# Bias rows loaded whole on the first queue, a longer warm-up, and another order on ScalarE

### Which function is being tuned?

```python
# x: (16, 512, 256), 16 heads of 16
def _kernel_exp(x):
    return jnp.exp(x - jnp.max(x, axis=-1, keepdims=True))
q_kern = _kernel_exp(q)            # q = x @ Wq.T + bq, by head
k_kern = _kernel_exp(k)            # k = x @ Wk.T + bk
kv = jnp.einsum('bhsd,bhse->bhde', k_kern, v)
k_sum = jnp.sum(k_kern, axis=2)
denom = jnp.einsum('bhqd,bhd->bhq', q_kern, k_sum) + 1e-06
y = jnp.einsum('bhqd,bhde->bhqe', q_kern, kv) / denom[..., None]
attn = y @ Wo.T + bo
x = layernorm(x + attn)
def _quantize(W):
    gamma = jnp.mean(jnp.abs(W))
    return jnp.clip(jnp.round(W / (gamma + EPS)), -1.0, 1.0)
h = relu(x @ _quantize(W1).T + b1)
x = layernorm(x + h @ _quantize(W2).T + b2)
```

### Which lines change?

The bias rows of query and key come from memory as 128 equal rows (256 KB where it was 2 KB), third on SyncE's queue, and so do the two bias rows of the later stages, which were spread by the transfer itself. The column constants and these later rows also move from ScalarE's queue to SyncE's. The spreading product and the copy of its result go, with their waits; TensorE runs 8 warm-up products where it ran 5. On ScalarE, all four exponentials of batch 0 and the first of batch 1 stand ahead of further items as the diff shows.

```diff
--- before.py
+++ after.py
@@ -18,7 +18,7 @@
 Q_EPS = 1e-5
 ROUND = 12582912.0
 DEN_EPS = 1e-6
-WARM_UP = 5
+WARM_UP = 8
 
 
 def attention_ffn_block(nc, x, bqk, lead, x_rest, x_second, w1_t, w2_t, wvo_t, consts, bo_b2, out):
@@ -51,7 +51,6 @@
         w2 = sb("w2", [P, NF, D])
         w1q = sb("w1q", [P, ND, F], F32R)
         w2q = sb("w2q", [P, NF, D], F32R)
-        bqk_row = sb("bqk_row", [1, 2 * D])
         bqk_rows = sb("bqk_rows", [P, 2 * D])
         bo_b2_rows = sb("bo_b2_rows", [P, 2, D])
         const_cols = sb("const_cols", [P, P + HEADS + ND + NF])
@@ -100,7 +99,7 @@
 
         ps = ctx.enter_context(nc.psum_tensor("ps", [P, 8, 512], F32))
 
-        WARM, BIAS = 6, 7
+        WARM = 6
         QK = [(0, 1, 2, 3), (4, 5, 6, 7)]
         G = (0, 4)
         KV = (1, 5)
@@ -121,8 +120,6 @@
         s_x1b2 = [sem(f"s_x1b2{b}") for b in range(NB)]
         s_out = sem("s_out")
         const_set = sem("const_set")
-        bias_done = sem("bias_done")
-        bias_ready = sem("bias_ready")
         w_abs = sem("w_abs")
         w_total = sem("w_total")
         w_scaled = sem("w_scaled")
@@ -207,12 +204,15 @@
 
             for c in range(ND):
                 load(lead_sb[:, c, :], lead[:, c, :], s_lead[c])
+            load(bqk_rows[:, :], bqk, s_w["bqk"])
             load(xt_rest[:, :, :], x_rest, s_xt_rest)
             load(xt_second[:, :, :], x_second, s_xt_second)
             load(w1[:, 0, :], w1_t[:, 0, :], s_w["w1_0"])
             load(xs[0][:, :, :], x[0].rearrange("(p j) c -> p j c", j=NJ), s_x[0])
             load(w1[:, 1, :], w1_t[:, 1, :], s_w["w1_1"])
+            load(const_cols[:, :], consts, s_w["consts"])
             load(wvo[:, :, :, :], wvo_t, s_w["wvo"])
+            load(bo_b2_rows[:, :, :], bo_b2, s_w["bo_b2"])
             for half in range(2):
                 rows = slice(half * NF // 2, (half + 1) * NF // 2)
                 load(w2[:, rows, :], w2_t[:, rows, :], s_w[f"w2_{half}"])
@@ -241,8 +241,6 @@
                 return xt_rest[:, c, (j - NJ // 2) * P:(j - NJ // 2 + 1) * P]
 
             def qk_part(b, j, c):
-                if b == 1 and j == NJ - 1 and c == 0:
-                    pe.wait_ge(bias_ready, 1)
                 part = mm(ps[:, QK[b][j], :], x_cols(b, j, c), lead_sb[:, c, 0:2 * D], c == 0, c == ND - 1)
                 if c == ND - 1:
                     part.then_inc(qk_done, 1)
@@ -359,10 +357,6 @@
             pe.wait_ge(const_set, 1)
             for _ in range(WARM_UP):
                 mm(ps[:, WARM, 0:P], ones[:, :], ones[:, :], True, True)
-
-
-            pe.wait_ge(s_w["bqk"], 16)
-            mm(ps[:, BIAS, :], ones[0:1, :], bqk_row[:, :], True, True).then_inc(bias_done, 1)
 
             for c in range(ND):
                 pe.wait_ge(s_lead[c], 16)
@@ -412,9 +406,6 @@
 
         @block.scalar
         def _(act):
-            act.dma_start(bqk_row[:, :], bqk).then_inc(s_w["bqk"], 16)
-            act.dma_start(const_cols[:, :], consts).then_inc(s_w["consts"], 16)
-            act.dma_start(bo_b2_rows[:, :, :].rearrange("p a d -> p (a d)"), bo_b2.to_broadcast([P, 2 * D])).then_inc(s_w["bo_b2"], 16)
 
             def exp_tile(b, j):
                 act.wait_ge(qk_shift, NJ * b + j + 1)
@@ -491,17 +482,13 @@
                 nc.scalar.activation(xs[b][:, j, :], xs[b][:, j, :], ACT.Identity, scale=rstd2[b][:, j:j + 1],
                                      bias=shift2[b][:, j:j + 1]).then_inc(res_ready, 1)
 
-            act.wait_ge(bias_done, 1)
-            nc.scalar.copy(bqk_rows[:, :], ps[:, BIAS, :]).then_inc(bias_ready, 1)
-            exp_tile(0, 0)
-            exp_tile(0, 1)
+            for j in range(NJ):
+                exp_tile(0, j)
             sums(0, 0)
-            exp_tile(0, 2)
-            exp_tile(0, 3)
+            exp_tile(1, 0)
+            k_sum_out(0)
+            exp_tile(1, 1)
             sums(0, 1)
-            exp_tile(1, 0)
-            exp_tile(1, 1)
-            k_sum_out(0)
             exp_tile(1, 2)
             sums(1, 0)
             exp_tile(1, 3)
@@ -663,7 +650,7 @@
                 nc.vector.tensor_scalar(xs[b][:, j, :], xs[b][:, j, :], mv2[b][:, j, 0:1], rstd2[b][:, j:j + 1],
                                         ALU.subtract, ALU.mult).then_inc(last_ready, 1)
 
-            dve.wait_ge(bias_ready, 1)
+            dve.wait_ge(s_w["bqk"], 16)
             for j in range(NJ):
                 qk_tile(0, j)
             for j in range(NJ - 1):
@@ -832,7 +819,6 @@
     nb, s, d = x.shape
     f = a["L0_ffn_b1"].shape[0]
     nj = s // P
-    row = lambda v: v.reshape(1, -1)
     split = lambda w: w.T.reshape(-1, P, w.shape[0]).transpose(1, 0, 2)
     heads_of = np.arange(P)[:, None] // (d // HEADS) == np.arange(P // (d // HEADS))[None, :]
 
@@ -843,10 +829,10 @@
         "wvo_t": np.stack([split(a["L0_attn_Wv"]), split(a["L0_attn_Wo"])], axis=1),
         "consts": np.concatenate([np.eye(P), np.tile(heads_of, (1, d // P)), a["L0_attn_bv"].reshape(d // P, P).T,
                                   a["L0_ffn_b1"].reshape(f // P, P).T], axis=1).astype(np.float32),
-        "bo_b2": row(np.concatenate([a["L0_attn_bo"], a["L0_ffn_b2"]])),
+        "bo_b2": np.tile(np.stack([a["L0_attn_bo"], a["L0_ffn_b2"]]), (P, 1, 1)),
     }
     shared = {n: np.ascontiguousarray(v) for n, v in shared.items()}
-    bqk = row(np.concatenate([a["L0_attn_bq"], a["L0_attn_bk"]]))
+    bqk = np.tile(np.concatenate([a["L0_attn_bq"], a["L0_attn_bk"]]), (P, 1))
 
     per = nb // NCORES
     x_t = x.reshape(nb, P, nj, d).transpose(0, 3, 2, 1).reshape(nb, d // P, P, s).transpose(0, 2, 1, 3)
```

### What does the profiler show before the change?

How to read it: one execution, slowest core, us unless ns; L and a number is a source line. 1 busy time by engine, 2 the same in 40 slices (tenths; PEclk the granted TensorE clock), 3 DMA queues, 4 the chain that set the end, 5 groups by cost and what they waited for, 6 DMA issues and landing times.

```text
span 92.1 us, 1095 instructions; the slowest of 8 cores (89.3 to 92.1 us)
## 1 busy us (share of the span) xinstructions
PE 79.2 (86%) x368; PEld 60.5 (66%) x368; DVE 56.1 (61%) x114; ACT 47.1 (51%) x77; POOL 38.4 (42%) x54
## 2 busy tenths in 40 slices
PE   5899999997999999997979995299859999989900
PEld 5623444434789799876847883199758788979900
DVE  0000098875899917996773679920754469996460
ACT  0420005585809969988746996200120999705220
POOL 2000038979449286004171535800480355525530
PEclk9999999999999999999999999855699999999995
DMA  1987899999400960930007800000009600001531
GB/s 17 275 166 134 150 208 173 354 420 345 182 4 0 138 97 6 175 47 4 0 0 109 123 0 0 0 7 0 0 4 137 91 0 0 0 7 75 217 107 57
DMA packets 4712, 8.81 MB, mean 96 GB/s; under 512 B 353, under 2 KB 3041, under 8 KB 4706
## 3 DMA queue, kind: packets, MB, share of 16 engines
q1 hardware_dynamic: 2304, 6.29, 23.4%
q0 software_dynamic: 2112, 2.10, 15.7%
q10 hardware_dynamic: 290, 0.34, 2.6%
HBM read 5.59 MB, written 1.05 MB: 72 GB/s over the span
## 4 chain that ended last, share of the span: by engine, by line
PE 33%; DMA 16%; ACT 13%; issue 12%; POOL 11%; DVE 9%; SPq 2%; POOLq 1%; DVEq 0%; ACTq 0%
PE ps L234 29%; DMA w<-w_t 16%; ACT h_full L486 6%; POOL k_tok L729 5%; DVE h_lo L646 3%; ACT h_hi L485 3%; PE ps L318 2%; POOL h_lo L762 2%; POOL qk_pre L717 2%; DVE xs L629 2%; SPq L206 2%; PE ps L288 2%; ACT x_hi L473 1%; ACT w1q L428 1%; ACT q_t L461 1%
## 5 line engine op out<-in xcount | busy, mean ns | idle before, releaser
L234 PE MATMUL ps<-w2q,h_hi 128*128 128x256 f32 x64 | 17.9, 312 | 4.8 <-POOL h_lo L762 2.5
L234 PEld LDWEIGHTS ps<-w2q,h_hi 128*128 128x128 f32 x64 | 13.6, 212 | 5.9 <-POOL h_lo L762 2.9
L234 PE MATMUL ps<-w2q,h_lo 128*128 128x256 f32 x64 | 17.4, 304 | 0.0
L717 POOL TENSOR_TENSOR qk_pre<-qk_pre,qk_max 128x512 f32<-128x512 f32 x8 | 8.5, 1064 | 14.7 <-DVE qk_max L550 14.7
L646 DVE TENSOR_TENSOR h_lo<-h_full,h_hi 128x512 fp32r<-128x512 f32 x10 | 11.0, 1105 | 4.7 <-ACT h_full L486 4.5
L234 PEld LDWEIGHTS ps<-w2q,h_lo 128*128 128x128 f32 x64 | 13.6, 212 | 0.1
L545 DVE TENSOR_TENSOR qk_pre<-ps,bqk_rows 128x512 f32<-128x512 f32 x8 | 5.5, 688 | 12.6 <-PE ps L234 12.6
L762 POOL TENSOR_TENSOR h_lo<-h_full,h_hi 128x512 fp32r<-128x512 f32 x6 | 8.4, 1404 | 8.0 <-DVE h_hi L642 8.0
L486 ACT ACTIVATE h_full<-ps,const_cols 128x512 f32<-128x512 f32 x16 | 10.7, 718 | 0.9 <-POOL h_lo L762 0.9
L421 ACT ACTIVATE qk_exp<-qk_pre 128x512 f32<-128x512 f32 x8 | 4.9, 624 | 11.8 <-POOL qk_pre L717 11.7
L234 PE MATMUL ps<-x_hi,w1q 128*128 128x512 f32 x32 | 10.0, 401 | 0.7 <-ACT x_hi L473 0.7
(11 more groups left out here) (73 smaller groups left out, 138.0 us busy)
## 6 DMA issues: line engine op xcount, KB each, us to landing
w<-w_t SPq DMA_DIRECT2D x4, 512.0 KB, 14.7
xs<-bo_b_rows POOLq DMA_DIRECT2D x4, 512.0 KB, 5.5
xs<-x SPq DMA_DIRECT2D x2, 512.0 KB, 14.5
lead_sb<-lead SPq DMA_DIRECT2D x2, 384.0 KB, 4.8
xt_second<-x_second SPq DMA_DIRECT2D x1, 512.0 KB, 11.4
wvo<-wvo_t SPq DMA_DIRECT2D x1, 512.0 KB, 14.9
out<-xs SPq DMA_DIRECT2D x1, 512.0 KB, 2.8
out<-xs SPq DMA_DIRECT2D x4, 128.0 KB, 1.9
```

What stands on the lines that cost most here:

```text
L234: return nc.tensor.matmul(dst, lhs, rhs, start=start, stop=stop)
L717: nc.gpsimd.tensor_tensor(heads(qk_pre[:, j, :]), heads(qk_pre[:, j, :]), qk_max[:, j, :].unsqueeze(2).to_broadcast([P, 2 * HEADS, HD]), A ...
```

### How long did it take before?

| what | value |
|---|---|
| time, median of 3 runs | 93.54 us (93.36 to 93.84) |
| the profiled execution: its own time | 93.93 us |
| its span (slowest core, core 4) | 92.1 us |
| spans of the eight cores | 89.3 to 92.1 us |
| busy share: TensorE, VectorE, ScalarE, GpSimd | 86%, 61%, 51%, 42% |
| chain that ended last: TensorE, DMA, ScalarE, issue, GpSimd, VectorE | 33%, 16%, 13%, 12%, 11%, 9% |
| load of weights in that chain | 16% |
| DMA: first queue, GpSimd's, ScalarE's | 6.29, 2.10, 0.34 MB |

### Did it help?

New time over old: 0.9647, so faster.

The changed kernel takes 90.48 us (median of 4 runs, 90.25 to 90.56), the kernel before 93.69 us (93.36 to 94.06, 4 runs). The ratio is 0.9647, with a 95% interval of 0.9596 to 0.9698: 3.2 us, or 3.5%, less. The spans of the eight cores are 86.1 to 88.7 us in the profiled execution, where they were 89.3 to 92.1 us.

A forecast was written before the change was run, and what follows sets the result against it. It took the first 31 us to be bound by the relay from query and key products through VectorE, GpSimd and ScalarE to the key sum. 2.0 + 1.3 + 0.8 = 4.1 us, two thirds (2.8 us) kept: 90.8 us, range 89.2 to 92.8.

The forecast's parts named there:

- the clock would rise sooner: TensorE at its higher level by the time the lead tiles run, so these end some 2.9 us sooner (6.46 less 3.60).
- its three terms: 2.0 us kept from faster lead tiles, 1.3 us from ScalarE's exponentials, 0.8 us from the key sum's copy: 4.1 us at most.
- the discount at the end: GpSimd's pace, weights landing about as late as before and later clock dips leave about two thirds of 4.1 us, 2.8 us.
- The reason given: Three more full warm-up products in place of a one-row product bring TensorE's higher level by the lead tiles.
- The cap itself: Second batch's columns land at about 13.5 us and were used at 15.5 us, so only 2.0 us can be kept.
- The step counted bytes: 256 KB of bias rows ahead of the columns roughly replace 256 KB on the other queue; landing stays within 1 us.
- 1.3 us for the exponentials: In ScalarE's order, exponentials no longer stand behind the first magnitude pass, which waited 1.33 us for its weights.
- 0.8 us for the key sum's copy: On ScalarE, the copy no longer stands behind another exponential; it began 0.8 us after its product ended (22.18, 23.01 us).
- all of it falls on the path to the end: The whole 2.8 us expected to arrive shortens the path to the kernel's end.
- The other side: Clock rises no earlier, bias rows delay columns and later weights about 1.9 us, VectorE waits: 94.2 us; slower chance 0.08.

### Why was the prediction right, and where it was not?

The prediction said 90.8 us, faster; 90.48 us was measured. That the clock would rise sooner, and that this would be worth much of the gain, was right. The total held by luck besides: two of its three terms were not there, one was too small, one source of time was not in the sum, and the discount at the end made up for it.

**The main cause.** TensorE is through the first query and key products 3.1 us sooner. On the slowest core its products on the second batch's columns begin at 12.37 us, where they began at 15.50 us, and from there to the end of the span it is 76.3 us, where it was 76.6 us. Of the 3.1 us, 1.2 us is an earlier start: the product that spread the bias row held TensorE until 5.77 us, though the first lead tile (the first columns and weights of query and key) had landed at 4.8 us, and without it the products on that tile begin at 4.56 us. The other 1.9 us is that these products now run at TensorE's higher level. With 5 warm-up products in the changed kernel the earlier start is there and the speed is not: the second batch's products began at 14.20 us and the kernel took 91.82 us, a ratio of 0.9864 to the kernel before. The last three warm-up products are worth the rest, 1.3 us by the medians and 2.0 us by the ratios.

TensorE can keep all of this only because the loads land sooner, now that the later bias rows (256 KB) are no longer fetched early by reading one row of memory 128 times. With 8 warm-up products in the kernel before and its loads as they were, a core that ran the lead tiles at the higher level could begin on the second batch's columns only when they had landed, at 13.92 us, and made the sum of the second batch's keys at 30.32 us (30.60 us in the kernel before), with ScalarE in its old order; a core of the same execution whose columns and weights landed 2.6 and 3.8 us sooner made it at 27.43 us. With the source of that one load alone changed in the kernel before, the columns landed 8.4 to 9.3 us after their issue instead of 9.8 to 11.6 us, at the same packets and bytes, and the time fell by a ratio of 0.9881, 1.1 us. With the load put back in the changed kernel, together with the column constants, the time was 93.67 us, and the whole gain was gone; but there it also delayed the lead tiles, which it had not done in the kernel before, so this loss is not the worth of the sooner columns alone. The changed kernel also issues this load later, at 6.2 us instead of 1.7 us, behind the columns and the first weights. That other source rows are enough is shown; whether the later place would have been enough by itself no run tells.

**The clock.** The prediction expected the higher speed by the lead tiles, 2.9 us sooner. On the slowest core these eight instructions took 6.46 us before and 3.9 us (1.96 + 1.98) after, with a wait of 0.60 us between. On five of the eight cores the first two or three were still slow, and the eight took 4.3 to 4.7 us. Instructions of 512 columns start 0.85 us apart at the lower level, 1.2 GHz, and 0.43 us at the higher, 2.4 GHz. The granted clock in the profile's row reads full in both, so this change of level is seen in the instructions' spacing only. The reason given, full warm-up products in place of a one-row product, was right too: with three of the eight warm-up products on one row, the engine busy all the while, the lead tiles stayed slow and the kernel took 92.57 us. The Trainium skill, "TensorE: Matmul & The Clock Gate", section "What's actually happening", says that the lower level is the default and that activity lifts it; the traces agree, and they add that one-row products did not serve.

**A term left out.** That the lead tiles' products would also begin sooner, once the spreading product was gone, is not in the prediction's sum. It was 1.2 us on the slowest core and 1.0 us in the mean of the eight.

**How much of it could be kept.** The prediction kept only 2.0 us, since it took the second batch's columns to land at 13.5 us, as before: the 256 KB of bias rows ahead of them would replace 256 KB on the other queue. The cap itself was sound, as the core that could begin only at 13.92 us shows. The landing was not. The columns landed at about 10.0 us, and their products began 3.1 us sooner. The step counted bytes; but with the same bytes on the same queues, and only the source of one load changed, they landed 2 to 3 us sooner. The Trainium skill, "DMA: Bandwidth & Descriptors", section "Issuing engines are not separate DMA queues", says that transfers of all issuing engines share the same 16 DMA engines and interleave. The traces agree, as a change to the load on ScalarE's queue alone changed when the loads on SyncE's queue landed; but sharing alone doesn't set the price, for bytes and packets stayed the same there.

**ScalarE's order.** The prediction added 1.3 us for the exponentials that no longer stand behind the weights' wait, and 0.8 us for the key sum's copy. This step failed: with the old order put back in the changed kernel the time was 90.09 us, no slower. The wait on weights that land at 17.2 us was in the chain of the kernel before, but the sooner loads took it away in any order: with the source of the bias rows changed alone, in the old order, ScalarE's pass over the weights' magnitudes began at 14.96 us and waited for no load. And the later copy of the key sum reached nothing on the path: TensorE began its total of the magnitudes, and with it everything behind, at 20.43 us with the new order and at 20.48 us with the old one. What the new order would give in the kernel before by itself no run shows. An estimate from the traces is small for the slowest core. From the second batch's first product to that batch's key sum it is 14.7 to 14.9 us in every kernel with the new order, whether the weights landed at 11.8 or at 16.9 us, and was 15.1 us on the slowest core before, so the order would give 0.3 us there; on the two cores where it was 16.2 us it would give about 1.4 us.

**The sum.** The terms came to 4.1 us, of which two thirds, 2.8 us, were to arrive. What arrived is 3.1 us at the start of the second batch's products and little besides: 3.4 us at the sum of the second batch's keys (30.60 to 27.20 us) and 3.4 us in the span (92.1 to 88.7 us). The discount of a third covered for two terms that were not there, and the 2.0 us was 1.1 us too small. That all of it falls on the path to the end was right: nothing of it was given back in the later stages.

**The other side.** The prediction's way to a slower kernel needed a clock that rises no earlier and loads that are delayed 1.9 us. Neither came; the loads went the other way. How those terms make its 94.2 us it does not say: 1.9 us on top of 93.54 us would be 95.4 us.

### What carries over to other kernels?

Count what a load costs its neighbours, not only its bytes: here a small row spread over 128 partitions by reading it 128 times was a slow transfer on seven of eight cores and held up the loads beside it, and 128 equal rows in memory cured it. When a kernel starts with a wait for its first tiles, cover all of the wait with full-height products, and put no one-row product between them and the work: here it both held the first tiles back and left them slow. Where two cures aim at the same wait, take their sum only after asking what each is worth once the other is in: here the new order was worth nothing behind the sooner loads, and the early clock almost nothing without them.

### What did the runs show of the hardware?

- One-row products did not bring TensorE to its higher level: with 16 warm-up instructions of 4.08 us in all, six of them on one row, the lead tiles ran at 0.79 us an instruction; with all on 128 rows, 3.75 us in all, at 0.49 us. Over the cores the eight lead instructions took 5.3 to 6.3 us in the first case and 3.9 to 4.7 us in the second.
- A 256 KB load whose source is one 2 KB row took, together with the 77 KB of constants on its queue, 32 to 47 us of DMA engine time on seven cores and 19 us on the eighth; with distinct rows it is 19 to 24 us on all eight, at the same 290 packets. The engine time of the other queue's 2304 packets did not change (313 to 345 us and 312 to 336 us), but its 512 KB load landed 10.7 to 11.6 us after its issue on the seven cores, 9.8 us on the eighth, and 8.4 to 9.3 us with distinct rows. Why the single row is slow to read was not tried.
- The effect differs from core to core in one execution. With the single row and the constants put back on ScalarE's queue in the changed kernel the columns landed after 8.0 to 8.3 us on four cores and 10.7 to 11.3 us on the four others.
